# A residual sum moved to POOL, a scaled normalisation moved to ACT, and six tiles' transposes three slots later

## The diff under test

The residual sum (`x1_sum`) goes from DVE to POOL, and the second normalisation (`x2`) from DVE, as a tensor_scalar, to ACT, as an activation with scale and bias. The offsets of the stages behind them move by one to three slots, and the transposes of tiles 0 to 5 go from offset 14 to 17, their copies on ACT from 15 to 18. Tile 6 keeps its offsets for these, and so do tiles 7 to 15.

```diff
@@ -606,6 +606,12 @@
                 pool.wait_ge(o_y_stats, t + 1)
                 pool.tensor_tensor(st[:, 9:10], st[:, 8:9], halfneg[:, :], ALU.pow).then_inc(o_y_rstd, 1)
 
+            def x1_sum(t):
+
+                pool.wait_ge(o_x_in[t % 2], (t // 2 + 1) * 16)
+                pool.wait_ge(o_y_ln, t + 1)
+                pool.tensor_tensor(x1[:, t, :], o_y[:, t % 2, :], o_x[:, t % 2, :], ALU.add).then_inc(o_x1_raw, 1)
+
             def x1_scale(t):
 
                 st = small[:, t % 4, 32:]
@@ -678,7 +684,7 @@
                 n = due(slot, EVAC_AT + 3)
                 if n is not None:
                     scaled(n)
-                mixing(slot, [(5, y_scale), (9, x1_scale), (12, x2_low)])
+                mixing(slot, [(5, y_scale), (7, x1_sum), (10, x1_scale), (13, x2_low)])
                 feeding(slot, [(4, fused_low)])
                 if slot in GATE_UP_AT:
                     load_gate_up(GATE_UP_AT.index(slot))
@@ -819,6 +825,16 @@
                 act.wait_ge(o_y_shift, t + 1)
                 act.activation(o_y[:, t % 2, :], o_y[:, t % 2, :], ACT.Identity,
                                scale=st[:, 9:10], bias=st[:, 10:11]).then_inc(o_y_ln, 1)
+
+            def x2(t):
+
+                st = small[:, t % 4, 32:]
+                act.wait_ge(o_x1_shift, t + 1)
+                wait(act, o_lo_ready, t - 1)
+                if t == 0:
+                    act.wait_ge(p_sT_done, TILES)
+                act.activation(o_x2[:, t % 2, :], x1[:, t, :], ACT.Identity, scale=st[:, 9:10], bias=st[:, 10:11])\
+                    .then_inc(o_x2_ready, 1)
 
             def x2_high(t):
                 act.wait_ge(o_x2_ready, t + 1)
@@ -884,7 +900,8 @@
                     output_weights(k)
                 if slot == BO_AT + GROUPS + 1:
                     output_bias()
-                mixing(slot, [(6, y_norm), (11, x2_high), (15, lambda t: x2_T(t) if t < 7 else None), (19, since(7, x2_T))])
+                mixing(slot, [(6, y_norm), (12, x2), (12, x2_high), (15, lambda t: x2_T(t) if t == 6 else None),
+                              (18, lambda t: x2_T(t) if t < 6 else None), (19, since(7, x2_T))])
                 if slot == FEED_AT + 3:
                     act.wait_ge(c_done, QUADS)
                 feeding(slot, [(1, silu), (3, fused_high)])
@@ -1194,12 +1211,6 @@
                 dve.tensor_scalar(st[:, 10:11], st[:, 6:7], st[:, 9:10], -1.0, ALU.mult, ALU.mult)\
                     .then_inc(o_y_shift, 1)
 
-            def x1_sum(t):
-
-                dve.wait_ge(o_x_in[t % 2], (t // 2 + 1) * 16)
-                dve.wait_ge(o_y_ln, t + 1)
-                dve.tensor_tensor(x1[:, t, :], o_y[:, t % 2, :], o_x[:, t % 2, :], ALU.add).then_inc(o_x1_raw, 1)
-
             def x1_bn(t):
                 dve.wait_ge(o_x1_raw, t + 1)
                 dve.bn_stats(small[:, t % 4, 32:38], x1[:, t, :]).then_inc(o_x1_chain, 1)
@@ -1219,16 +1230,6 @@
                 dve.wait_ge(o_x1_rstd, t + 1)
                 dve.tensor_scalar(st[:, 10:11], st[:, 6:7], st[:, 9:10], -1.0, ALU.mult, ALU.mult)\
                     .then_inc(o_x1_shift, 1)
-
-            def x2(t):
-
-                st = small[:, t % 4, 32:]
-                dve.wait_ge(o_x1_shift, t + 1)
-                wait(dve, o_lo_ready, t - 1)
-                if t == 0:
-                    dve.wait_ge(p_sT_done, TILES)
-                dve.tensor_scalar(o_x2[:, t % 2, :], x1[:, t, :], st[:, 9:10],
-                                  st[:, 10:11], ALU.mult, ALU.add).then_inc(o_x2_ready, 1)
 
             def fuse(n, i, u):
                 dve.wait_ge(up_done, n + 1)
@@ -1255,8 +1256,8 @@
                     n = due(slot, EVAC_AT + at)
                     if n is not None:
                         stage(n)
-                mixing(slot, [(4, y), (4, y_bn), (4, y_aggregate), (4, y_var_eps), (6, y_mean_shift), (7, x1_sum),
-                              (7, x1_bn), (8, x1_aggregate), (8, x1_var_eps), (10, x1_mean_shift), (10, x2)])
+                mixing(slot, [(4, y), (4, y_bn), (4, y_aggregate), (4, y_var_eps), (6, y_mean_shift), 
+                              (9, x1_bn), (9, x1_aggregate), (9, x1_var_eps), (11, x1_mean_shift)])
                 feeding(slot, [(2, fuse)])
 
             def operand_sums(c):
@@ -1657,7 +1658,8 @@
                     if n is not None:
                         weighted(n, t)
                 mixing(slot, [(g, lambda t, g=g: project(t, g)) for g in range(GROUPS)] + \
-                             [(14, lambda t: x2_transposes(t) if t < 7 else None), (17, since(7, x2_transposes))])
+                             [(14, lambda t: x2_transposes(t) if t == 6 else None),
+                              (17, lambda t: x2_transposes(t) if t < 6 else None), (17, since(7, x2_transposes))])
                 feeding(slot, [(0, gate), (1, up)])
                 u, rest = divmod(slot - DOWN_AT, 2)
                 if rest == 0 and 0 <= u < CTILES:
```

## The computation

```python
# attention: 16 heads of 32, latent 128, causal; c is layer-normalised with ln_g, ln_b
scores = einsum('bhsl,bhtl->bhst', q_lat, c) / sqrt(128)      # masked, then softmax -> w
o = heads(w @ v) @ Wo_h                                       # per head
attn = o @ Wo.T + bo
# feed-forward: int8 weights with a scale per column, 512 -> 2048 -> 512
ffn(x) = ((silu(x @ w_gate * s_gate) * (x @ w_up * s_up)) @ w_down) * s_down

x = x + layernorm(attn(layernorm(x)))
x = x + layernorm(ffn(layernorm(x)))
```

## Baseline

| what | value |
| --- | --- |
| median of three runs | 678.11 us |
| time of the profiled execution | 676.46 us |
| its span in the profile | 674.7 us |
| busy: TensorE (PE) | 636.7 us, 94% |
| busy: VectorE (DVE) | 443.6 us, 66% |
| busy: ScalarE (ACT) | 348.8 us, 52% |
| busy: GpSimd (POOL) | 359.1 us, 53% |
| chain that ended last | PE 73%, DVE 10%, ACT 5%, POOL 5%, issue 5% |
| granted TensorE clock, mean | 0.991 |

### Profiler output for the unedited kernel

One profiled execution on the slowest core, in us unless ns is written; L12 is line 12 of the kernel. 1 busy time (PEld: TensorE's weight loads), 2 busy tenths in 40 slices (PEclk: granted clock), 3 DMA queues, 4 the chain that ended last, 5 costly groups with the idle time before them and its releaser, 6 DMA issues.

```text
span 674.7 us, 12569 instructions
## 1 busy us (share of the span) xinstructions
PE 636.7 (94%) x4618; PEld 384.0 (57%) x4618; DVE 443.6 (66%) x876; ACT 348.8 (52%) x578; POOL 359.1 (53%) x448
## 2 busy tenths in 40 slices
PE   7879989998999999989999999999999999999996
PEld 6756445554544444434445444478846886488842
DVE  4968777666777888875565567666674667556643
ACT  4544666655665555555344432367623773267610
POOL 5785567776764544555355545977531433223420
PEclk8989999999999999999999999999999999999999
DMA  9454434333334332434115100000001000000001
GB/s 227 110 143 119 112 99 115 92 82 80 81 83 95 87 86 82 116 126 136 32 32 141 32 0 1 31 33 1 1 17 48 1 1 1 32 33 1 1 17 47
DMA packets 55644, 43.44 MB, mean 64 GB/s; under 512 B 31200, under 2 KB 45600, under 8 KB 55584
## 3 DMA queue, kind: packets, MB, share of 16 engines
q1 hardware_dynamic: 51072, 36.19, 20.0%
q0 software_dynamic: 3232, 6.29, 3.2%
q10 hardware_dynamic: 1280, 0.16, 0.2%
HBM read 26.77 MB, written 12.71 MB: 59 GB/s over the span
## 4 chain that ended last, share of the span: by engine, by line
PE 73%; DVE 10%; issue 5%; ACT 5%; POOL 5%; DMA 1%; POOLq 0%; SPq 0%; ACTq 0%; DVEq 0%
PE PS L1687 20%; PE PS L1737 11%; PE PS L1554 10%; PE PS L1566 7%; PE PS L1587 7%; PE PS L1509 4%; PE PS L1426 3%; DVE rowmax L1133 2%; PE PS L1455 2%; ACT REG_P L810 2%; PE PS L1527 1%; PE PS L1530 1%; PE PS L1511 1%; DMA REG_P<-in_L_attn_Wuv 1%; PE PS L1578 1%
## 5 line engine op out<-in xcount | busy, mean ns | idle before, releaser
L810 ACT ACTIVATE REG_P<-PS,kscale 128x512 f32<-128x512 f32 x160 | 106.9, 689 | 89.1 <-PE PS L1527 49.9
L1133 DVE TENSOR_REDUCE rowmax<-PS 128x1 f32<-128x512 f32 (+3 forms) x176 | 108.6, 631 | 62.6 <-PE PS L1511 62.3
L1687 PE MATMUL PS<-OT,REG_W 128*128 128x256 f16 x1152 | 132.1, 273 | 1.6 <-ACT STK L912 1.2
L1687 PEld LDWEIGHTS PS<-OT,REG_W 128*128 128x128 f16 x1152 | 112.0, 98 | 18.2 <-issue 2.4
L579 POOL TENSOR_SCALAR_AFFINE_SELECT REG_P<-REG_P 128x256 f32<-128x256 f32 (+1 forms) x160 | 59.4, 377 | 68.6 <-ACT REG_P L810 67.7
L1509 PE MATMUL PS<-STK 96*128 96x512 f16 (+3 forms) x256 | 64.6, 304 | 7.8 <-DVE rowmax L1133 7.6
L1566 PE MATMUL PS<-WoT,OT 128*128 128x512 f32 x128 | 64.8, 600 | 1.0 <-DVE REG_W L1076 0.6
L1587 PE MATMUL PS<-OT,REG_W 128*128 128x512 f16 x256 | 59.5, 379 | 0.0
L1737 PE MATMUL PS<-REG_P 128*128 128x512 f16 x192 | 57.1, 379 | 0.4 <-POOL REG_P L720 0.4
L1737 PE MATMUL PS<-STK,REG_P 128*128 128x512 f16 x192 | 57.1, 379 | 0.0
L715 POOL TENSOR_TENSOR REG_P<-w_e,REG_P 128x512 f16<-128x512 f32 x24 | 27.8, 1157 | 45.9 <-ACT REG_P L943 45.9
(11 more groups left out here) (194 smaller groups left out, 1216.4 us busy)
## 6 DMA issues: line engine op xcount, KB each, us to landing
REG_W<-in_L_attn_x SPq DMA_DIRECT2D x32, 256.0 KB, 2.9
STK<-SX SPq DMA_DIRECT2D x48, 128.0 KB, 3.1
STK<-SK SPq DMA_DIRECT2D x48, 128.0 KB, 3.5
SX<-REG_W SPq DMA_DIRECT2D x16, 256.0 KB, 3.3
SK<-REG_W SPq DMA_DIRECT2D x16, 256.0 KB, 2.3
out_x<-WoT SPq DMA_DIRECT2D x16, 256.0 KB, 2.0
REG_W<-in_L_ffn_w_gate POOLq DMA_DIRECT2D x4, 512.0 KB, 3.6
REG_W<-in_L_ffn_w_up POOLq DMA_DIRECT2D x4, 512.0 KB, 3.6
```

The costliest lines, as they stand in the source:

```text
L810: act.activation(prob[:, n % 2, k, :], bank(2 + v % 2), ACT.Exp, scale=kscale[:, 2:3])\
L1133: dve.tensor_reduce(rowmax[:, n % 2, heads[0]:heads[-1] + 1, s], PS[:, u % 2, 0:len(heads) * w].rearrange("p (i c) -> p i c", c=w), AX.X, ...
L1687: last = pe.matmul(dst[:, m, :].rearrange("p (s t) -> p s t", t=P), w(m, kk), xs(kk, part), start=(start and m + kk + part == 0), stop=(m ...
```

## A guess before measuring

Attention's chain of waits was taken to run on TensorE, then DVE; some 1.0 us a period before TensorE limits, 5.5 us in all, and nothing from tiles 7 to 15, gave 672.5 us, range 667 to 678.5.

## Measured

Run time went up by 1.3%.

The changed kernel takes 686.57 us (median of six runs, 685.3 to 689.95), against 678.7 us before in the same comparison: a ratio of 1.0134 with a 95% interval of 1.0098 to 1.0169. It is slower by 1.3%; the forecast of 672.5 us and its range of 667 to 678.5 us were missed.

The account below looks back on a forecast made before the run.

Parts of the forecast that it names:

- The operations leave DVE for engines that have room: Attention with mixing: residual sum (0.58 us) and second normalisation (0.97) leave DVE; POOL takes 1.15, ACT 0.81, both with room.
- The gain in attention, 1.0 us in each of five to six periods, 5.5 us in all, until TensorE is the limit: Attention, tiles 0 to 5: at most 1.55 us a period, about 8.5; TensorE limits first, so 1.0 a period, 5.5 us.
- Tiles 7 to 15 gain nothing, and so cost nothing: First feed-forward chunk: TensorE is busy for 81.92 of 82.00 us, so taking the work off DVE gives nothing there.
- The later transposes cost nothing: Transposes moved to later slots: no cost, for their results are wanted many slots later.
- The slower case, 0.5 us lost in order in each of 16 tiles, 686 us: POOL and ACT queues: moved work waits for other engines' statistics, no DVE gain, 686 us; slower by over 1%: 0.08.

## Review

### Why the prediction was wrong

The main cause is the residual sum on POOL and where it was put, in two places. In attention it held up a small instruction on DVE, the negated row maxima (1.27 us in place of 0.17), and with it operands that TensorE waits for. In the first feed-forward chunk ("feeding"), where tiles 7 to 15 follow each other closely, the sum on POOL and the later slots delayed one tile's low half, the last part that its transposes need, and TensorE stood idle for 3.4 us. The change made the kernel slower by 1.3% (686.57 us). With POOL's sum one slot later in tiles 0 to 6, so that it no longer meets DVE's negated row maxima, the kernel took 680.01 us; with tiles 7 to 15 left as they had been, 678.86 us; with both, 672.96 us, which is 0.7% faster than before the change.

- **The operations leave DVE for engines that have room.** The step that failed. The prediction priced the sum by its time on POOL, 1.15 us, and looked at how busy POOL was. The sum took 1.27 us there, but it also held DVE: the negated maxima, 0.17 us on their own, began 0.02 us after it and ended with it after 1.27 us. The transposed softmax sums came 1.1 us later for it, and TensorE waited 6.0 us for them in five periods. The Trainium skill, page "SBUF — State Buffer", section "Who interferes with whom", says that VectorE and GpSimd share one pair of SBUF ports, that a VectorE instruction in a two-port mode contends with GpSimd for it, that whichever issues first holds the pair for its whole instruction while the other blocks, and that tensor_scalar is among the operations that can enter such a mode; the timing in this trace agrees, 1.27 us beside 1.27 us, though no run shows the port itself. The same section of the Trainium skill says that a tensor_reduce never contends on this chip; in the kernel with both edits two row maxima ran under POOL's sum at 0.65 and 0.63 us, their usual time. A sign was there beforehand: the second normalisation on DVE, also a tensor_scalar, took from 545 to 1921 ns for the same shape, and the instance of 1.92 us began under a POOL operation of 1.26 us. These are its row and POOL's in the trace of before:

```profile
286.35 1.92 DVE L1230 TENSOR_SCALAR REG_W<-V,small 128x512 f32<-128x512 f32 x1
...
286.00 1.26 POOL L585 TENSOR_TENSOR OT<-OT,TR 128x512 f32<-128x512 f32 x1
```

- **TensorE and the clock.** A second loss followed that no term of the sum had. In the period of tile 5 TensorE was busy for 0.43 of 3.00 us, and then its granted clock was 0.50, 1.2 GHz, for 3.4 us; 16 matmuls that take 1.85 to 1.93 us elsewhere took 3.56, some 1.7 us lost. All five profiles with the collision show a dip of 3.4 us in attention, and the one of them with two dips took 119.3 us for attention, where the four with one took 117.6 to 117.7. The profiles of before and of the two kernels without the collision show none there.
- **The gain in attention, 1.0 us in each of five to six periods, 5.5 us in all, until TensorE is the limit.** The sign was right; a period's gain and the limit were not. Without the collision the stretch of attention took 112.0 us against 115.2, a gain of 3.2 us. A period took 16.10 us against 16.40, only 0.3; the last one, in which the second normalisation had taken its 1.92 us on DVE, shrank by 1.7 us (15.03 against 16.73 from one negated maxima to the next). TensorE did not become the limit: it was busy for 15.24 of the 16.10 us and waited 3.1 us in five periods for row maxima, against 1.8 before; in the period read, DVE took them behind the residual's statistics. The times are less sharp than the traces: the kernel with both edits gained 4.6 us, with an interval of about 2.9 to 6.4, so a gain of 5.5 us in all is not excluded. The collision took 117.7 - 112.0 = 5.7 us, the clock dip among them, and turned the gain of the stretch into a loss of 2.5 us.
- **Tiles 7 to 15 gain nothing, and so cost nothing.** The first half was right, the second was never argued. Before the change TensorE had no gap there, and tile 10's low half was ready with little to spare: some 0.9 us, an estimate from its start 38.3 us into feeding, the 2.0 us from there to the transposes in the changed kernel, and the transposes at 41.2 us before. As changed the low half started at 42.6 us. Feeding grew from 87.2 to 90.6 us, through one wait of 3.4 us, and the rest from 268.0 to 269.4 us. The larger part of the delay came with the sum on POOL, which there stood in order behind other work: with the old offsets kept and the sum alone moved, the low half started at 41.0 us and the kernel took 681.61 us; with the normalisation alone moved, 38.3 us and 679.55 us; with both moved, 41.2 us and 683.08 us. The rest came with the new offsets: these tiles follow each other every three or four slots, and one slot more for a tile's last stages puts them behind the next tile's first stages in the same in-order queues.
- **The later transposes cost nothing.** Right for tiles 0 to 5: in no profile does TensorE wait for their low halves. But the longest single wait is for transposes that were not moved, those of tile 10.
- **The slower case, 0.5 us lost in order in each of 16 tiles, 686 us.** The time agrees by luck, the mechanism does not. The loss is not spread: it is five waits of 1.1 to 1.4 us, one clock dip, one wait of 3.4 us and some 1.2 us of waits after feeding. It also had no DVE gain, while there was one of 3.2 us underneath. A chance of 0.08 for slower was too small for a change that rests on two new links between engines.

Some things stay open. The stretch after feeding is 1.4 us longer as changed and 0.1 us shorter with tiles 7 to 15 as before. Most of it is TensorE's waits for ACT and POOL, 3.1 us in that stretch as changed, 1.9 before and 1.8 with these tiles as before; what makes those two late there was not followed. In the medians the changed feeding costs 0.0127 of the time before (a ratio of 1.0134 against 1.0007 with tiles 7 to 15 as before), about 8.6 us, while the profile of the changed kernel shows 3.4 + 1.4 = 4.8 us. Two things could fill the gap, and one profile for each kernel cannot tell. The kernel that shares this feeding code, with the sum a slot later in attention, had a clock dip of 3.4 us in feeding and took 92.3 + 269.3 us for the two stretches, 6.6 us above the kernel with both edits; such dips may come in more executions. And the profile of the changed kernel reached the first projection 3.2 us later than the one with tiles 7 to 15 as before, through the wait for a transfer (4.2 us against 1.0); if that comes in most of its executions, it is part of the medians but not of feeding.

### What to carry to other kernels

An operation moved from VectorE to GpSimd can still hold VectorE while it runs: look up which VectorE instructions will run beside it. Here a tensor_scalar beside it was held and row maxima reduced from PSUM were not, and one slot was worth 0.8%. Where tiles overlap closely, check the in-order queue of every engine for the next tile's work before giving a stage a later slot; and where TensorE has no gap, count every new link as a possible cost, not as zero.

### What the runs showed of the hardware that was not expected

- A DVE instruction of 16 elements a partition, 0.17 us alone, took as long as the POOL instruction beside it, 1.27 us; the length of the loss was set by the other engine.
- A stretch of about 3 us in which TensorE is mostly idle can cost some 1.7 us more: after 0.43 us of work in 3.00 us the granted clock was 0.50 for 3.4 us, and every profile that had the collision shows such a dip in attention. It does not always come: the wait of 3.4 us in feeding was followed by a dip in one of two profiles only.
